# Graph layer 0: who supplies the relation rows of every other quad of edge chunks

## The edit

Even quads gather no relation rows: all four chunks are selected by TensorE, with a fourth `relation` call at the end of the slot. Odd quads are as before. The one-hots of two quads share seven chunk places (four and three) where they had two times three. To have the room, `stats` and `s_sum` move into the tail of `dst_f`.

```diff
--- before.py
+++ after.py
@@ -53,7 +53,7 @@
 COUNT_HOTS = 3
 SEG_RING = 1024
 ACT_HOTS = 3
-POOL_REL = ((0,),)
+POOL_REL = ((), (0,))
 PASSES, PASS_COLS, LAST_COLS = 8, 512, 256
 COUNT_RING, STORE_COLS = 256, 64
 ROW_PAIRS = 2
@@ -203,7 +203,8 @@
         bias = {n: sb(f"bias_{n}", [P, D]) for n in ("msg", "upd", "b1l", "b2l")}
         rdeg = sb("rdeg", [P, NB])
         ddst = sb("ddst", [P, NB])
-        s_sum = sb("s_sum", [P, NB])
+        s_sum = dst_f[:, EB * P - NB:EB * P]
+        assert EB * P >= 2 * (D + 2) + 6 * NB + 12
         small = sb("small", [P, 8])
 
         chunk_info = sb("chunk_info", [P, max(3 * NDP, WORK1 * D)])
@@ -1350,6 +1351,11 @@
 
             made = [(g, c) for g in range(NG) for c in range(chunks_of(g)) if c not in pool_rel(g)] if first else []
 
+            def hots_of(g):
+
+                at = (GC - len(POOL_REL[0])) * P if g % 2 else 0
+                return at, at + (GC - len(POOL_REL[g % 2])) * P
+
             def products(g):
 
                 return sum(chunks_of(i) - len(pool_rel(i)) for i in range(g))
@@ -1361,8 +1367,8 @@
                     layer_sems.append(tmp.enter_context(nc.semaphore(f"{name}_f{k}")))
                     return layer_sems[-1]
 
-                stats = sb(f"fstats{k}", [P, 2, 6], F32, tmp)
                 spare = dst_f[:, 2 * (D + 2):]
+                stats = spare[:, 5 * NB:5 * NB + 12].rearrange("p (r f) -> p r f", r=2)
                 mv = spare[:, 0:2 * NB].rearrange("p (b f) -> p b f", f=2)
                 rstd = spare[:, 2 * NB:4 * NB].rearrange("p (f b) -> p f b", f=2)
                 degs = spare[:, 4 * NB:5 * NB]
@@ -1384,7 +1390,8 @@
                     hot = lent_rows("hot", P, fast_w).rearrange("p (r c w) -> p r c w", r=MSGS, c=GC)
                     types_i = lent_seg("types_i", RP).bitcast(I32).rearrange("p (r e) -> p r e", r=TYPES)
                     type_off = lent_rows("type_off", RP, fast_w).bitcast(F16).rearrange("p (k e) -> p k e", k=ACT_HOTS)
-                    type_hot = sb("ftype_hot", [RP, 2, RK, made_w], F32R, tmp)
+                    type_hot = sb("ftype_hot", [RP, RK, (2 * GC - sum(map(len, POOL_REL))) * P], F32R, tmp)
+                    assert len(POOL_REL) == 2
                     s_type_off = lsem("s_type_off")
                     vec = lent_rows("vec", P, fast_w).rearrange("p (r f) -> p r f", r=2)
                     vT = lent_seg("vT").rearrange("p (r f) -> p r f", r=2)
@@ -1610,7 +1617,8 @@
                                 if g >= 2:
                                     act.wait_ge(s_rel_mm, products(g - 1))
                                 for kk in range(ACT_HOTS):
-                                    last = act.activation(type_hot[:, g % 2, kk, 0:n], type_off[:, kk, 0:n], ACT.Relu,
+                                    at = hots_of(g)[0]
+                                    last = act.activation(type_hot[:, kk, at:at + n], type_off[:, kk, 0:n], ACT.Relu,
                                                           bias=ones[0:RP, 0:1], scale=-1.0)
                                 last.then_inc(s_type_hot, 1)
 
@@ -1768,7 +1776,8 @@
                             if g >= 2:
                                 dve.wait_ge(s_rel_mm, products(g - 1))
                             for kk in range(ACT_HOTS, RK):
-                                last = dve.tensor_scalar(type_hot[:, g % 2, kk, 0:n], types_i[:, g % TYPES, 0:n],
+                                at = hots_of(g)[0]
+                                last = dve.tensor_scalar(type_hot[:, kk, at:at + n], types_i[:, g % TYPES, 0:n],
                                                          type_id[:, kk:kk + 1], None, ALU.is_equal)
                             last.then_inc(s_type_last, 1)
 
@@ -1987,10 +1996,11 @@
                             if r >= 3:
                                 before, chunk = made[r - 3]
                                 pe.wait_ge(s_msg, GC * before + chunk + 1)
+                            at = hots_of(g)[0] + i * P
                             for kk in range(RK):
                                 for part in range(2):
                                     last = pe.matmul(relation_bank[r % 3][:, 0:RW],
-                                                     type_hot[:, g % 2, kk, i * P:(i + 1) * P],
+                                                     type_hot[:, kk, at:at + P],
                                                      rel_pairs[:, kk, part, :],
                                                      start=(kk == 0 and part == 0),
                                                      stop=(kk == RK - 1 and part == 1))
@@ -2140,6 +2150,8 @@
                                     relation(s, 2)
                                 for i in counts_at(2 * s + 1):
                                     count_product(i)
+                                if s < NG:
+                                    relation(s, 3)
                                 if 1 <= s <= NG:
                                     sums(s - 1)
                                 for b in at(s, 0):
```

## The computation

```python
h_src = h_hc[src]
r_uv = r_hc[edge_type]
m = clifford_linear(h_src * r_uv, msg_w, msg_b)
gate = sigmoid(r_uv.reshape(E, -1) @ gate_w.T + gate_b)
m = m * gate * norm
h_agg = segment_sum(m, dst, num_segments=num_nodes)
h_out = clifford_linear(h_hc + h_agg, upd_w, upd_b)
x = layernorm(x + h_out)
# then three times: segment_mean(h[src]) @ Wl.T + bl + h @ Wr.T
```

## Where the time went without the edit

| | before |
|---|---|
| time, median of 3 (range) | 3447.76 us (3447.05 to 3451.25) |
| profiled execution: its time / its span | 3451.08 / 3449.0 us |
| busy in the span: PE / DVE / ACT / POOL | 2979.5 / 2496.4 / 2339.9 / 2135.7 us |
| busy from 300 to 1500 us: PE / DVE / ACT / POOL | 1043 / 1019 / 875 / 879 us of 1200 |
| granted TensorE clock from 300 to 1500 us | 0.97 to 0.99 |

### Its profile

How to read it: one execution, slowest core, us unless ns; L and a number is a source line. 1 busy time by engine, 2 the same in 40 slices (tenths; PEclk the granted TensorE clock), 3 DMA queues, 4 the chain that set the end, 5 groups by cost and what they waited for, 6 DMA issues and landing times. The chain is left out here.

```text
span 3449.0 us, 55957 instructions
## 1 busy us (share of the span) xinstructions
PE 2979.5 (86%) x17027; PEld 2541.9 (74%) x17027; DVE 2496.4 (72%) x5700; ACT 2339.9 (68%) x4157; POOL 2135.7 (62%) x1993
## 2 busy tenths in 40 slices
PE   5558888888888888888699999879999969999985
PEld 4447777777777777777488888768888857888774
DVE  7868888888888888888566655746666655666676
ACT  1057777777777777777388877668787838777761
POOL 5267777777777777777265555656556556555551
PEclk6579999999999999999799999999999989999997
DMA  4246555555556565556476655476556547666542
GB/s 130 79 123 164 157 158 157 156 151 159 155 152 166 153 166 155 161 156 165 139 249 191 190 177 180 146 237 201 184 181 193 171 141 253 191 196 195 180 140 76
DMA packets 345442, 575.72 MB, mean 167 GB/s; under 512 B 44709, under 2 KB 242678, under 8 KB 345142
## 3 DMA queue, kind: packets, MB, share of 16 engines
q1 hardware_dynamic: 249753, 316.82, 29.7%
q0 software_dynamic: 91872, 252.80, 26.4%
q10 hardware_dynamic: 3517, 2.48, 0.3%
HBM read 487.13 MB, written 84.78 MB: 166 GB/s over the span
## 5 line engine op out<-in xcount | busy, mean ns | idle before, releaser
L1485 POOL DMA_INDIRECT rows_arena<-table_h,src_idx x936 | 993.1, 1061 | 737.5 <-DVE row_pairs L1827 394.6
L2055 PE MATMUL bank<-wide_counts,h_pairs 128*128 128x512 f32 (+1 forms) x4704 | 1058.9, 381 | 66.8 <-ACT wide_counts L1635 47.0
L1485 POOL DMA_INDIRECT rows_arena<-table_scaled_x,src_idx x782 | 872.7, 1116 | 373.9 <-issue 253.2
L2055 PEld LDWEIGHTS bank<-wide_counts,h_pairs 128*128 128x128 f32 x4704 | 842.2, 191 | 226.9 <-issue 72.6
L1992 PE MATMUL bank<-rel_pairs,ftype_hot 125*128 125x258 f32 x4688 | 723.6, 302 | 51.0 <-ACT ftype_hot L1613 51.0
L1835 DVE TENSOR_TENSOR h_pairs<-rows_arena,h_pairs 128x512 fp32r<-128x512 f32 x600 | 400.0, 683 | 409.4 <-ACT h_pairs L1632 407.1
L1992 PEld LDWEIGHTS bank<-rel_pairs,ftype_hot 125*128 125x128 f32 x4688 | 633.0, 194 | 83.3 <-ACT ftype_hot L1613 51.2
L1635 ACT CAST wide_counts<-rows_arena 128x1024 fp32r<-128x1024 bf16 (+1 forms) x600 | 634.9, 1058 | 22.3 <-DMA rows_arena<-edge_counts 22.2
L1656 ACT CAST rows_arena<-bank 128x448 bf16<-128x448 f32 (+1 forms) x940 | 427.4, 507 | 221.2 <-DVE fcount L1815 130.8
L1632 ACT CAST h_pairs<-rows_arena 128x512 fp32r<-128x512 f32 x600 | 367.7, 613 | 291.1 <-PE bank L2055 244.7
L1613 ACT ACTIVATE ftype_hot<-rows_arena,ones 125x384 fp32r<-125x384 f16 x588 | 318.7, 607 | 132.4 <-PE bank L1992 131.4
(11 more groups left out here) (186 smaller groups left out, 3261.2 us busy)
## 6 DMA issues: line engine op xcount, KB each, us to landing
rows_arena<-edge_counts SPq DMA_DIRECT2D x273, 512.0 KB, 3.9
edge_counts<-fcount SPq DMA_DIRECT2D x60, 832.0 KB, 7.2
rows_arena<-in_edge_type_dram SPq DMA_DIRECT2D x195, 187.5 KB
rows_arena<-table_h SPq DMA_DIRECT2D x36, 512.0 KB, 7.9
rows_arena<-table_h,src_idx POOLq DMA_INDIRECT x936, 3.7
rows_arena<-table_scaled_x,src_idx POOLq DMA_INDIRECT x782
table_h<-chunk_info SPq DMA_DIRECT2D x96, 128.0 KB, 4.0
rows_arena<-edge_counts SPq DMA_DIRECT2D x39, 256.0 KB, 2.9
```

Of the source, the lines that this page charges most:

```text
L1485: pool.indirect_dma_start(out=rows[:, g % ring, c, :], out_offset=None, in_=table[:, :], in_offset=bass.IndirectOffsetOnAxis(ap=src_idx[:, ...
L2055: last = pe.matmul(bank[2 + h][:, 0:cols_of(w)], h_pairs[:, v % HALVES, part, b % HALF, h * P:(h + 1) * P], wide_counts[:, v % HALVES, b % ...
```

## On the chip

Run time went up by 3.6%.

| | before | after |
|---|---|---|
| time, median (range) | 3447.69 us (3444.61 to 3451.25, 8 runs) | 3572.15 us (3565.02 to 3577.50, 8 runs) |
| busy of 300 to 1500 us: PE / DVE / ACT / POOL | 1043 / 1019 / 875 / 879 us | 1051 / 955 / 851 / 739 us |
| granted TensorE clock there | 0.98 | 0.97 |
| quads in 1200 us | 638 / 4 = 159.5 | 589 / 4 = 147.3 |

The change makes the kernel 3.6% slower: the ratio is 1.0359, 95% interval 1.0347 to 1.0372, which is 124.5 us. The forecast was 3475 us and at most 3520 us.

What follows compares the result with a forecast made beforehand. The prediction took DVE to set the pace in layer 0, with PE's added matmuls fitting its waits; 13 us for DVE's wider one-hot plus 15 us for PE-ACT ordering made 28 us slower: 3475 us, 8 in 10 between 3435 and 3520 us.

Steps and rivals of the forecast that it cites:

- The gathers do not limit the stage: Layer 0's quad loop: taking one gather of about 1.03 us off GpSimd in every other quad buys nothing on the path.
- The size on ACT: ACT's six one-hot passes grow by perhaps 0.1 us each, 59 us in all.
- The direction: Whole kernel: slower, chance 0.68; within 0.2% 0.14; faster by over 0.2% 0.18.
- fit, barely: PE in layer 0: busy 1,043 of 1,200 us, so the added 98 us of matmuls find room.
- the ordering between PE and ACT: Fourth product behind the second count product delays ACT's one-hots and later staging: 0.15 us per pair, 15 us in all.
- into slack: ACT's wider one-hot passes, 59 us in all, are taken up by ACT's slack and add nothing to the sum.
- The other term of the sum: DVE's one-hot grows by 128 columns, near 0.13 us, so 13 us in all.
- The size of a product: PE's eight added matmuls per pair of quads: 0.154 us each, so 1.23 us, 121 us over 98 pairs.
- The named danger: Fourth product stands behind the second count product, so ACT's one-hots for quad s+2 wait: 15 us in all.
- DVE sets the pace: Layer 0's quad loop: DVE bounds it, 160 quads in 1,200 us, 7.5 us each.
- The way to a faster kernel: Fewer GpSimd descriptors slowing DVE and DMA rings: every quad 0.15 us shorter, near 3420 us; faster by over 0.2% 0.18.

## Review

### Why the prediction was wrong

**What was right.** The gathers do not limit the stage. With 98 of them gone GpSimd only waited longer for free places, 280.5 us in 1200 us where it had waited 97.8 us. The size on ACT was right: 0.11 us more for each of six passes of 512 columns, where 0.1 us had been forecast. The direction was right, slower.

**The step that failed.** The prediction took the 1.0 us per quad in which PE waited as room, let the added matmuls (98 us per 1200 us by its reckoning) "fit, barely", at a price of nothing, and put 15 us on the ordering between PE and ACT. The change cost 124.5 us, eight times that term, 1.27 us for each of the 98 pairs of quads. From 300 to 1500 us PE was busy 6.54 us and idle 0.98 us per quad before, and busy 7.14 us and idle 1.01 us with the change. The quad grew from 7.52 to 8.15 us, and the added work went on top of the idle time and not into it. The wider ACT passes were also put at nothing, as going "into slack"; by themselves they cost 17 us. The other term of the sum, 13 us for DVE's wider one-hot, was too large: a pass of 512 columns took 439 ns against 384 ns for 384, so 0.055 us and not 0.13 us, 5 us in 98 quads.

**The main cause.** PE's waits were not free room but a link in a ring between PE and ACT, and an order on ACT made the ring long. ACT can write the next one-hots only when the last relation product of a quad is done; it then makes the type passes before it stages the next count; in the 78 of 196 quads that have two count products in a row on PE, the second waits for that staging (2.09 us in one such quad of the trace); and only then do the next relation products start. What the change adds stands inside this ring: another product on PE ahead of the release, and 0.65 us of wider passes on ACT. The wait therefore did not shrink as PE filled (110.4 us in 1200 us before, 124.1 us after), and ACT's own wait for the last product doubled, from 107.2 to 211.1 us. When ACT's staging was merely put ahead of its type passes, with every matmul and every wide pass of the change kept, the time fell from 3572.15 to 3506.43 us, 66 us of the loss. The same exchange in the kernel before brought 10 us. So 56 us of the 124.5 us are shown to come from this order on ACT, which costs far more once the change's work is added. Half of the 66 us came back as idle time of PE (1.01 us down to 0.83 us per quad) and half as faster matmuls (busy time 7.14 us down to 6.96 us per quad for the same 44.8 matmuls). ACT's longer wait by itself is no measure of the loss: with a product computed twice in the kernel before it was 194.7 us, and that kernel lost only 43 us.

**What the ring costs in clock.** In the change's trace a stretch of 3.6 us with PE busy for 1.33 us was followed by 3.4 us at a granted clock of 0.61, and sixteen matmuls that take 2.22 us at full clock took 3.45 us. Over 1200 us the granted clock was 0.98 before, 0.97 with the change and 1.00 with the change and the staging moved ahead. By the clock record of the traces TensorE ran at half clock for 44 us of these 1200 us before, 79 us with the change and 10 us with the staging moved. With the change the clock fell 23 times, each time beside a wait of PE of 1.1 us or more; of the 31 waits of 1.8 us or more, 20 had such a fall beside them and 11 had none. Of this the Trainium skill, TensorE: Matmul & The Clock Gate, "HAM oscillation — how this bites in real kernels", says that a matmul loop that waits for its next operands can be throttled anew at every step and pay the transition each time; the trace agrees in part, with slow matmuls behind the 2.09 us wait and none behind a wait of 1.09 us in the kernel with the staging moved, but not at every wait, and at shorter ones than the 3 to 5 us of the page's example.

**The rest.** PE's added work by itself, tried as a product computed twice in every even quad of the kernel before, cost 43 us, of about 88 us of matmul time. The wider passes by themselves cost 17 us, of 63 us. Together they make 60 us, and with the staging moved ahead in both, the kernels with and without the change lie 66 us apart (3506.43 and 3440.13 us). That the two figures are near each other suggests that this is the price of the added work itself; it is not shown. With the fourth product cut to a quarter and all else kept, the kernel lost 80 us against before instead of 124 us, so a good third of the loss goes with those six matmuls. Of the added matmul time about half came through when it was added alone, and of the added ACT time a quarter; with the change 124.5 us came through of the 151 us of both. With the product computed twice PE's idle time fell from 0.98 to 0.77 us per quad, so a part of it was room for that work; with the change it was none (1.01 us). Between the kernel with the wide passes alone (17 us lost) and the one with the wide passes and a quarter of the fourth product (80 us lost) lie 63 us, for two matmuls in 98 quads, an estimated 22 us by 0.90 us for eight, the missing gathers, and a release of ACT and of DVE's last message that comes later in PE's order. No run separates these.

**The size of a product.** The prediction put 1.23 us on a product, busy time divided by count. In a row of products one more takes 0.90 us (1.32 us for eight matmuls, 2.22 us for sixteen), so 88 us and not 121 us in 98 pairs. The Trainium skill, TensorE: Matmul & The Clock Gate, "Step-by-step: what each phase is for", says that the drain of one matmul overlaps the filling of the next, and that only an isolated one cannot hide its drain. The trace fits that, as the first eight took 1.32 us and the next eight 0.90 us; no run here shows the drain itself. This mistake ran in the other direction than the miss; the smaller work cost more than the larger was forecast to.

**The named danger.** The prediction blamed the place of the fourth product behind the slot's last count product. Moved ahead of it, the kernel took 3561.54 us, a ratio to before of 1.0332 (1.0309 to 1.0355) against 1.0359 (1.0347 to 1.0372): nothing clear of noise. The account by the ring had expected 20 to 60 us from this move and missed as well. The order that was shown to matter is on ACT, and it was already in the kernel before.

**DVE sets the pace.** This was half true. Before, DVE waited little for others (7.6 us for products), and shortening the ring there gained only 10 us; but computing a product twice, which gives DVE nothing to do, cost 43 us. Two engines were close to their limit at once. With the change DVE waits 74.2 us in 1200 us for products, 0.50 us per quad where it was 0.05 us, while its busy time grew by 0.09 us per quad (6.39 to 6.48 us). It no longer sets the pace alone.

**The way to a faster kernel.** The prediction gave a chance to fewer gathers making DVE and the DMA rings faster. DVE's messages from PSUM took 417 ns with the change and 413 ns before, those from gathered rows 418 ns in both, so nothing of it is to be seen.

**What stays open.** With the staging moved ahead the change still costs 56 us against before, and the cause of this part is argued and not shown. So is the cause of the 63 us between the wide passes alone and the kernel with a quarter of the fourth product.

### What to carry to other kernels

An engine's wait can be counted as room only if the one it waits for doesn't wait for it in turn. Before counting a wait as slack, follow it once around: who releases it, what that engine does first, and what released that engine. Where two full engines hand work back and forth, put the short reply that the other waits for ahead of the long pass that nobody waits for yet; and price one more item of a stream from two lengths of the stream, not from busy time divided by count.

### What the runs showed of the hardware

A wait of about 2 us could be enough to be followed by matmuls at half clock, in a stage where PE is busy for 88% of the time: 3.45 us for sixteen matmuls instead of 2.22 us, with a granted clock of 0.61 over 3.4 us. With the longest wait for staging at 1.4 us instead of 2.3 us, the granted clock of the whole 1200 us rounded to 1.00. Not every such wait does it: of 31 PE waits of 1.8 us or more with the change, 11 had no fall of the clock beside them.
